# Delta rule and experts as one stage, in the order of image pairs

## The chip, the cores and the metric

The kernel runs on the eight cores of one Trainium2 chip. The 32 images are split over the cores, four to a core, and every core runs the same program with all of the weights. No core talks to another. The time is device microseconds of the slowest core; lower is better. Engines are named as the profile names them: PE (TensorE matmul), PEld (its weight loads), DVE (VectorE), ACT (ScalarE), POOL (GpSimd), SP (SyncE, which here only issues DMAs).

## What is computed

Per image h is 256 tokens of 256 channels. There are 16 heads of 16 channels. Everything is float32 except one fp8/bf16 projection of the first block.

```python
h = edge(x)                                  # gray image, 3x3 filters
h = h + feature_attention(layernorm(h))      # causal, 16 heads
h = h + fp8_linear(layernorm(h))
# from here on: the two parts that the change rearranges
x1 = layernorm(h)
q, k, v = silu(short_conv(x1 @ Wq.T)), ...   # 4-tap causal convolution
beta = sigmoid(x1 @ Wb.T);  q, k = l2norm(q), l2norm(k)
for t in range(256):                         # delta rule, per head
    v_new = (v[t] - k[t] @ S) * beta[t]
    S = S + outer(k[t], v_new)
    o[t] = (q[t] * 16**-0.5) @ S
h = h + (rmsnorm(o) * o_norm_w) @ Wo.T
p = softmax(layernorm(h) @ router);  gate = p where rank < 2 else 0
h = h + sum_e gate[e] * (gelu(layernorm(h) @ w_in[e] + b_in[e]) @ w_out[e] + b_out[e])   # 8 experts
```

## The kernel before, in words

The program of a core is three blocks, one after the other: `front`, `delta_rule`, `back`. Each block has its own instruction lists, one for each engine, and a block begins when all engines have left the one before (about 311.9 us and 503.5 us of the profiled execution).

**front** takes the four images one behind the other through everything up to q, k, v and beta. Its last round already prepares the delta rule of images 0 and 1 (`GramPath`): squares and their sums for the norms (`squares`, `head_sums`, `sums_out`, `norm`, `weights`), k and v turned to tokens (`turn_kv`, `k_tokens`, `weigh`), and the products k k^T of the 32-token chunks (`gram` on PE, `kk_out` on DVE). For the gram, k is first copied once for each of the 8 heads of a half with all other heads zeroed (`one_head_scalar`, `one_head_pool`, `one_head_vector`), so that one matmul over 128 rows gives 8 heads: 16 matmuls of 256 columns an image.

**delta_rule** works in chunks of 32 tokens. For each image the matrix of a chunk is inverted by forward substitution: 31 steps of a multiply (L1485) and a subtract (L1490) on lanes of all 128 partitions, sizes (i+1)(31-i), from 31 up to 256 and down to 31. The data take the way over DRAM: kk stored (L307), spread over the lanes (`spread`, L1498), substituted, stored (`store`, L1504) and placed as block-diagonal inverses (`place`, L1518). In `before` DVE substitutes images 0, 2 and 3, each half a substitution behind the other (`LAG` 16), and POOL substitutes image 1 beside it. Meanwhile PE and ACT form q k^T (`scores`, L1787: 8 matmuls of 512 columns an image, each with a one-head copy of q by ACT, L1696, and an evacuation, L1703); POOL masks them (L1557), after the last substitution step of DVE. Then come w and v (`apply`, L1809, letters W and V; their other half of heads is added by DVE, w and v, L1596; T and t turn v back to tokens). The scan runs over 8 chunks with a pair of images at once: 14 steps, in turn `update` (PE L1850) with `new_state` (DVE L1624), and `predict` (PE L1834) with `new_u` (DVE L1619). Each waits for the other engine. The strings `BESIDE` and `LAST` say which other work each engine does behind each step: letters of one word list, which PE, ACT and DVE all walk through, each taking its own letters. W/V of images 2 and 3 lie beside scan 0, the outputs O of images 0 and 1 beside scan 1, then `LAST` has the remaining outputs, norms, and the lead-in of image 0's experts.

**back** runs the experts: 8 for each of 4 images. Expert e is `up` (PE L2192, letter U in the new kernel), gelu on ACT (L2137), `down` (PE L2201, letter D) and `add` on DVE (L2096, letter A; two instructions of 256 elements). `up` is issued one expert ahead, and two PSUM buffers each lie between the engines. The lead-in of the next image (projection `Wo`, residual, layernorm, transpose, logits, gates) lies among the experts of the image before.

Of the kernel before, what the change touches and what calls it, by code (L numbers as in the profile page):

```python
# [63 lines left out]
def tower(nc, x, scharr, taps, ident, causal, first, parity, place, same_head, head_sum, w_qkv, b_qkv, w_out, b_out,  # L64
# [5 lines left out]
    with ExitStack() as ctx:  # L70
# [20 lines left out]
        wide = [sb(f"one_head_then_expert_weights{i}", [P, E * CT * C]) for i in range(2)]  # L91
        wo_h2 = sb("m_wo_and_h2", [P, 4, C])
        tiles = dict(first=sb("m_first", [P, E, E]), nw=sb("m_nw", [P, 1]),
                     wr=sb("m_wr", [P, CT, E]), bi=sb("m_bi", [P, E, CT]), bd=sb("m_bd", [E, C]),
                     wo=wo_h2[:, 0:CT, :], h2=wo_h2[:, CT:CT + NT, :],
                     wi=wide[0][:, :].rearrange("p (e c n) -> p e c n", e=E, c=CT),
                     wd=wide[1][:, :].rearrange("p (e c n) -> p e c n", e=E, c=CT))
# [3 lines left out]
                 (tiles["wo"], w1_o.rearrange("(c p) n -> p c n", p=P)), (tiles["h2"], image(h_dram, 0))]  # L101
        experts = [(wide[i], w.rearrange("e (c p) n -> p (e c) n", p=P)) for i, w in enumerate((w_in, w_dn))]
        lead = LeadIn(nc, ctx, shared, tiles)
        loads = Loads(small, experts, ctx.enter_context(nc.semaphore("expert_stage_loaded")),
                      ctx.enter_context(nc.semaphore("expert_weights_loaded")))
        delta_rule(nc, NB, shared, banks, path, lead, wide, wo_h2, loads)
        middle.close()
        back(nc, NB, shared, tiles, lead, loads, h_dram, out)


class Loads:

    def __init__(self, small, experts, s_small, s_experts):
        self.small, self.s_small, self.small_done = small, s_small, 16 * len(small)
        self.experts, self.s_experts, self.experts_done = experts, s_experts, 16 * len(experts)

    def wait(self, eng):
        eng.wait_ge(self.s_small, self.small_done)  # L120
        eng.wait_ge(self.s_experts, self.experts_done)
# [2171 lines left out]
```

## Time and profile before

| | us |
|---|---|
| median of 3 runs of the kernel | 642.16 (641.8 to 662.79) |
| the profiled execution | 639.91 |
| its span on the slowest core (core 0) | 638.1 |
| spans of the eight cores | 629.1 to 638.1 |
| mean granted TensorE clock, core by core | 0.822 to 0.849 |

| busy on core 0 | us | share |
|---|---|---|
| PE | 477.1 | 75% |
| DVE | 382.5 | 60% |
| ACT | 196.9 | 31% |
| POOL | 172.5 | 27% |

The span is that of core 0; 1.8 us lie between it and the time of the same execution. A share is a mean over stages that differ: each stage has to be read by itself. A granted clock of 1.00 stands for 2.4 GHz and 0.50 for 1.2 GHz; a stage between them ran partly at one level and partly at the other.

### The profile page before, as it was taken

How to read it: one execution, taken by the hardware profiler on the slowest of the kernel's cores; microseconds unless marked ns; L12 is line 12 of the kernel's file. 1: busy time of each engine (PE TensorE's matmuls, PEld its weight loads, DVE VectorE, ACT ScalarE, POOL GpSimd, SP SyncE). 2: the span in 40 equal slices, each digit the busy share in tenths (PEclk: the TensorE clock that was granted, in tenths of full speed). 3: DMA queues.
4: the chain of work that ended last, by engine and by line, in shares of the span. 5: the costliest groups of instructions: out<-in, count | busy, mean ns of one | idle time of the engine just before them, and what ended most of it. 6: DMA issues, size and time to landing. Idle time of an engine off the chain costs nothing. (4 is left out here: it accounts for less than half of the span.)

```text
span 638.1 us, 8452 instructions; the slowest of 8 cores (629.1 to 638.1 us)
## 1 busy us (share of the span) xinstructions
PE 477.1 (75%) x3300; PEld 345.0 (54%) x3300; DVE 382.5 (60%) x843; ACT 196.9 (31%) x341; POOL 172.5 (27%) x194
## 2 busy tenths in 40 slices
PE   1568768679867757865473852778899699999997
PEld 0335445446545545544342411457677488888885
DVE  6243655854877397287969999965354334343422
ACT  0125114422602441235462980300011322323121
POOL 0201000307125311415239680049900201010100
PEclk9976567889966976786767995959987699999999
DMA  5502001000000000001232045431800000100000
GB/s 167 137 2 50 1 0 52 2 16 2 2 1 16 1 1 17 1 0 50 33 67 66 20 51 120 79 68 34 243 23 1 16 18 2 33 1 17 0 17 16
DMA packets 52440, 23.05 MB, mean 36 GB/s; under 512 B 38943, under 2 KB 50737, under 8 KB 52401
## 3 DMA queue, kind: packets, MB, share of 16 engines
q1 hardware_dynamic: 52180, 22.46, 14.2%
q8 instruction: 26, 0.43, 0.3%
q14 instruction: 13, 0.11, 0.1%
q10 hardware_dynamic: 221, 0.06, 0.0%
HBM read 16.22 MB, written 6.29 MB: 35 GB/s over the span
## 5 line engine op out<-in xcount | busy, mean ns | idle before, releaser
L2192 PE MATMUL m_pH<-lanes_then_lead_in,head_then_expert_weights 128*128 128x256 f32 x256 | 62.9, 390 | 0.0
L54 POOL TENSOR_TENSOR idle_pool<-idle_pool 1x1 f32<-1x1 f32 x14 | 5.1, 367 | 211.4 <-DVE ln_mv L791 209.8
L2096 DVE SCALAR_TENSOR_TENSOR m_acc<-m_pY,m_gate,m_acc 128x256 f32<-128x256 f32 x56 | 24.5, 480 | 59.7 <-PE m_pY L2201 59.7
L2201 PE MATMUL m_pY<-head_then_expert_weights,m_hid 128*128 128x256 f32 x256 | 60.3, 379 | 0.0
L825 DVE TENSOR_TENSOR att<-p_b,causal 128x768 f32<-128x768 f32 x32 | 30.5, 952 | 41.0 <-PE p_b L1197 41.0
L2192 PEld LDWEIGHTS m_pH<-lanes_then_lead_in,head_then_expert_weights 128*128 128x128 f32 x256 | 48.8, 195 | 7.7 <-issue 1.3
L2137 ACT ACTIVATE m_hid<-m_pH,m_bi 128x256 f32<-128x256 f32 x64 | 26.8, 469 | 82.7 <-PE m_pH L2192 82.7
L2201 PEld LDWEIGHTS m_pY<-head_then_expert_weights,m_hid 128*128 128x128 f32 x256 | 48.4, 190 | 6.5
L1197 PE MATMUL p_b<-feats 64*128 64x256 f32 (+1 forms) x256 | 41.3, 458 | 13.2 <-DVE att L825 12.8
L1557 POOL TENSOR_TENSOR d_qk_causal<-d_qk_causal,causal 128x512 f32<-128x512 f32 x32 | 39.3, 1293 | 42.7 <-DVE m_wo_and_h L1490 42.7
L1197 PEld LDWEIGHTS p_b<-feats 64*128 64x128 f32 x256 | 30.0, 253 | 29.1 <-DVE att L825 16.4
L1211 PE MATMUL p_c<-att,vv 128*32 128x128 f32 x384 | 19.6, 358 | 29.8 <-DVE att L825 29.8
L1787 PE MATMUL p_pair<-head_then_expert_weights,qkv_of_images 128*128 128x512 f32 x44 | 27.1, 726 | 19.5 <-ACT d_qk_causal L1703 17.5
L1167 PE MATMUL p_pair<-gray,band 66*64 66x256 f32 x192 | 30.0, 478 | 13.3 <-DVE gray L731 13.3
L1211 PEld LDWEIGHTS p_c<-att,vv 128*32 128x32 f32 x384 | 13.1, 140 | 34.0 <-DVE att L825 33.4
L1167 PEld LDWEIGHTS p_pair<-gray,band 66*64 66x64 f32 x192 | 16.3, 170 | 24.9 <-DVE gray L731 13.3
L1327 PE MATMUL p_pair<-xT,w 128*128 128x256 f32 x96 | 27.0, 441 | 0.7 <-ACT xT L1108 0.7
L1696 ACT ACTIVATE head_then_expert_weights<-qkv_of_images,head_sum 128x256 f32<-128x256 f32 x64 | 26.4, 501 | 0.0
L1047 ACT ACTIVATE fsq<-p_a,sqscale 128x1024 f32<-128x1024 f32 x16 | 17.8, 1113 | 25.5 <-PE p_a L1180 25.5
L1485 POOL TENSOR_TENSOR d_lane_products<-d_lane_y,lanes_then_lead_in 128x31 f32<-128x31 f32 (+15 forms) x31 | 21.6, 698 | 14.2 <-DMA lanes_then_lead_in<-scr_lanes_k 12.0
L1787 PEld LDWEIGHTS p_pair<-head_then_expert_weights,qkv_of_images 128*128 128x128 f32 x44 | 8.6, 218 | 30.8 <-ACT d_qk_causal L1703 16.5
L909 DVE SCALAR_TENSOR_TENSOR yc<-raw,cwh,yc 128x256 f32<-128x256 f32 x54 | 24.1, 514 | 0.0
(269 smaller groups left out, 994.1 us busy)
## 6 DMA issues: line engine op xcount, KB each, us to landing
head_then_expert_weights<-in_w_in SPq DMA_DIRECT2D x1, 2048.0 KB, 10.4
head_then_expert_weights<-in_w_dn SPq DMA_DIRECT2D x1, 2048.0 KB, 15.9
xin<-in_x SPq DMA_DIRECT2D x12, 132.0 KB
xin<-in_x SPq DMA_DIRECT2D x24, 65.0 KB
scr_lanes_k<-d_kk_of_chunks SPq DMA_DIRECT2D x3, 512.0 KB, 2.6
scr_h<-h SPq DMA_DIRECT2D x4, 256.0 KB, 2.1
lanes_then_lead_in<-scr_lanes_k SPq DMA_DIRECT2D x8, 128.0 KB, 3.4
d_inverse_wide<-scr_lanes_y SPq DMA_DIRECT2D x8, 128.0 KB, 3.5
```

The source lines that it names most:

```text
L825: nc.vector.tensor_tensor(att[:, w % 2, :, :], psc[:, :, 0:T + P], causal[:, :].unsqueeze(1).to_broadcast([P, 2, T + P]), ALU.mult).then_i ...
L1167: last = mm(pf[j * TR:(j + 1) * TR, f, i * C:(i + 1) * C], band[:, dx, f, :], gray[:, 2 * i + j, dx:dx + C], start=(dx == 0), stop=(dx == 2))
L1197: last = mm(psc[:, i, cols], feats[rows, 1, PAIR_OF[w], keys], feats[rows, 0, PAIR_OF[w], queries], start=True, stop=True)
L1211: last = mm(ppv[VW * i:VW * i + VW, z % 2, dst], vv[:, a, h, :], att[:, i // 2, i % 2, cols], start=first, stop=end)
L1327: last = mm(pf[:, r % 2, o * T:(o + 1) * T], w1[:, k, (2 * r + o) * P:(2 * r + o + 1) * P], xT3[:, k, :], start=(k == 0), stop=(k == CT - 1))
L1557: TT(heads, heads, causal[:, 0:P].unsqueeze(1).to_broadcast([P, GH, P]), ALU.mult).then_inc(s_mq, 1)
L1696: last = A(q_head[:, c, h, :], q[n][:, c, :], ACT.Copy, scale=head_sum[:, h:h + 1])
L1787: mm(p_g[m % GB][:, :], k[n][:, c, half], q_head[:, c, h:h + GH, half], start=True, stop=True).then_inc(s_g, 1)
L2096: last = nc.vector.scalar_tensor_tensor(acc[:, t, :], pY[e % 2][:, t, :], gate[parity][:, t, e:e + 1], (acc if e else h3[parity])[:, t, :] ...
L2137: last = A(hid[:, e % 2, c, :], pH[e % 2][:, c, :], ACT.Gelu_apprx_tanh, bias=bi[:, e, c:c + 1])
L2192: last = mm(pH[e % 2][:, f, :], wi[:, e, c, f * P:(f + 1) * P], xT[parity][:, c, :], start=(c == 0), stop=(c == CT - 1))
L2201: last = mm(pY[e % 2][:, t, :], hid[:, e % 2, c, t * P:(t + 1) * P], wd[:, e, c, :], start=(c == 0), stop=(c == CT - 1))
```

## The change

`delta_rule` and `back` become one block, `tail`, in which the four images go in pairs. DVE substitutes images 0 and 1 (image 1 eight steps behind), POOL substitutes nothing. W, V, T and scan 0 of the first pair follow, then the outputs, the lead-in and the experts of images 0 and 1. The substitution of images 2 and 3 is cut into 66 half steps, letter z on DVE (a half step is one multiply, or one subtract, of both images): 14 lie beside the last seven steps of scan 0, 8 in `LEAD[0]`, 44 among the first eleven experts. W, V, T of the second pair and steps 0 to 5 of scan 1 lie among experts 11 to 15; steps 6 to 13 (`GAP`) and `LEAD[1]` follow with no expert beside them, then the 16 experts of images 2 and 3.

```diff
-        ON_VECTOR = [n for n in range(NB) if n != ON_POOL];  LAG = (STEPS + 1) // 2
-        BESIDE = ("W20 W21,W22 W23,V20 V21 w2,V22,V23,W30 v2,W31 T2,W32 t2,W33,V30 w3,V31,V32 V33,v3,T3 t3",
-                  "O04 O00,O01,O02,O03,O14 O10 e0,O11 K0,O12 n0,O13,q0,e1 R0,K1 r0 n1,,q1,R1 r1")
-        LAST = "m0 O24 O20 O21 O22 O23 e2 P0 a0 K2 O34 O30 O31 O32 O33 n2 q2 e3 l0 K3 R2 X0 r2 x0 n3 q3 R3 r3"
+    LAG0, LAG1 = 8, 2
+        BESIDE_SCAN = ",,,,,,,O04 z z,O00 z z,O01 z z,O14 z z,O10 z z,O11 z z,z z"
+        LEAD = ("O02 O03 e0 K0 z n0 z O12 O13 e1 q0 z H2 j2 R0 r0 P0 z a0 K1 z n1 l0 X0 x0 z q1 L0 z m0 z R1 r1 H3 j3",
+                "O24 O20 O21 O22 O23 e2 K2 n2 O34 O30 O31 O32 O33 q2 R2 r2 P2 e3 a2 K3 n3 l2 X2 x2 q3 L2 m2 R3 r3")
+        GAP = ("s6 p2 F20 f20,s7 F21 f21,s8 F22 f22,s9 F23 f23 p3,s10 F30 f30,s11 F31 f31,s12 F32 f32,s13 F33 f33")
+        BESIDE_EXPERT = ("z|z c0 z,z|G0 g0 B0 b0,z z|P1 a1 z z,z z|l1 X1 x1 z z,z z|L1 m1 z z,z z|c1 z z,"
+                         "z z|G1 g1 B1 b1 z z,z z|z z,"
+                         "z z z|z z,z z z|z z,z z z|z z z,|W2 w2 V2 v2,T2 t2 W3 w3|V3 v3 T3 t3,s0|s1,s2|s3,s4|s5,"
+                         "|c2,|G2 g2 B2 b2,|P3 a3,|l3 X3 x3,|L3 m3,|c3,|G3 g3 B3 b3,|,|,|,|,|,|,|,|,|")
+        PLAN = works("W0 w0 V0 v0 W1 w1 T0 t0 V1 v1 T1 t1")
+        ...                                  # scan 0, LEAD[0], then for each expert m:
+                PLAN += [("U", *divmod(m + 1, E))]
+            PLAN += works(between_) + [("D", *divmod(m, E))] + works(behind)
+            if m % (2 * E):
+                PLAN += [("A", *divmod(m - 1, E))]
```

PE, ACT, DVE and POOL all walk this one list in order. Before it, DVE does:

```diff
             path.sums_out(dve, 1)
             path.weights(dve, 1)
-            path.weigh(dve, 1)
             path.kk_out(dve, 1, kk)
-            nc.vector.memset(inv[0][:, :, :], 0.0).then_inc(s_clear, 1)
+            between = {slot: (step, dve, n, *to) for slot, step, n, *to in (
+                (0, path.sums_out, 2), (1, path.weights, 2), (2, path.kk_out, 2, kk),
+                (4, path.sums_out, 3), (5, path.weights, 3), (7, path.kk_out, 3, kk),
+                (10, path.weigh, 0), (15, path.weigh, 1))}
+            for slot in range(LAG0 + STEPS):
+                substitute(0, slot, LAG0, multiply)
+                substitute(0, slot, LAG0, subtract)
```

The waits between experts are as before: `down` of expert m waits for the `add` of m-2, which the list places at the end of segment m-1.

```diff
+            def down(n, e):
+                m = n * E + e
+                pe.wait_ge(s_hid, m + 1)
+                if m >= 2:
+                    pe.wait_ge(s_acc, m - 1)
```

No one-head copies are made. `gram` and q k^T take 32-row slices of k and q, where ACT zeroes the even or the odd heads (`by_parity`, `q_by_parity`: two copies an image). q k^T of the first pair is evacuated by ACT and masked by POOL, that of the second pair is evacuated and masked by DVE in one instruction of 1024 elements. There are four `fill`s an image, of four matmuls of 32 rows and 256 columns each:

```diff
+                for r in range(QUADS):
+                    heads = slice(r * 2 * D, (r + 1) * 2 * D)
+                    last = self.nc.tensor.matmul(self.p_gram[r][i * CH:(i + 1) * CH, cols], self.k[n][heads, c, chunk],
+                                                 k_par[heads, c, :, chunk], start=True, stop=True)
+            def fill(n, f):
...
+                        last = mm(pair[:, i, a * T:(a + 1) * T], k[n][heads, c, half], q_par[heads, c, :, half],
+            def filled(n, f):
+                TT(of_fill(n, f).rearrange("p i a k t -> p (i a k) t"),
+                   pair[:, :, :].rearrange("p i (m t) -> p (i m) t", t=P),
+                   causal[:, 0:P].unsqueeze(1).to_broadcast([P, 4 * NT, P]), ALU.mult).then_inc(s_mq2, 1)
```

A gram is now 64 matmuls of 64 columns an image. `apply` sums even and odd heads in PSUM, so w and v need one ACT copy each and no DVE instruction. `weigh` is four DVE instructions instead of two. The bias of the experts is added to h3 ahead of them (`biased`, b) instead of to the sum at the end. POOL clears both inverses, masks, and does the layernorm power and the router's exponentials. SP's queue, in order: `spread(0)`, kk 1 stored, `spread(1)`, kk 2 and 3 stored, the small weights, `load(0)`, the expert weights; `store(0)`, `place(0)`, `spread(2)`, `store(1)`, `place(1)`, `spread(3)`; `load(1)`, `load(2)`, `leave(0)`; `store(2)`, `place(2)`, `store(3)`, `place(3)`; `load(3)` and the other three `leave`s.

(`spread(2)` and `spread(3)` wait for the lanes of images 0 and 1 to be done; `leave` stores an image of the output.)

## Rows read from the trace of the kernel before

**Rows 1.** Busy time by stage, core 0, from the end of front:

```profile
311.90:325.00 13.10, 5.92 (x21) 4.75 (x22) 11.77 (x15) 8.31 (x16) 4.77 (x8) 0.50 0.45 87
325.00:355.40 30.40, 18.33 (x113) 10.16 (x111) 25.18 (x54) 15.80 (x36) 20.19 (x32) 0.75 0.27 50
355.40:387.20 31.80, 17.88 (x46) 6.80 (x38) 31.77 (x65) 25.22 (x59) 23.23 (x31) 0.91 0.23 36
387.20:424.10 36.90, 20.35 (x286) 12.64 (x286) 35.82 (x100) 5.63 (x9) 0.00 (x1) 0.73 0.40 86
424.10:455.00 30.90, 27.40 (x379) 22.43 (x378) 13.75 (x20) 2.75 (x4) 30.90 (x26) 0.92 0.39 90
455.00:485.90 30.90, 27.29 (x265) 21.96 (x264) 14.61 (x24) 3.62 (x7) 8.46 (x9) 0.80 0.31 99
485.90:505.50 19.60, 13.39 (x183) 11.76 (x181) 7.57 (x18) 7.71 (x13) 1.27 (x4) 0.85 0.03 6
505.50:634.00 128.50, 128.48 (x597) 110.13 (x596) 45.81 (x145) 31.31 (x74) 14.86 (x13) 0.98 0.04 12
```

**Rows 2.** Chain that ended last, in order of time, one piece:

```profile
513.58 1.73 PE m_pY L2201 x8
```

**Rows 3.** Timeline of DVE at the start of delta_rule:

```profile
311.93 4.87 DVE L210 TENSOR_SCALAR head_then_expert_weights<-qkv_of_images,head_sum 128x512 f32<-128x512 f32 x4 [0.31 <-PEq L430]
...
321.63 3.47 DVE L1670 MEMSET d_inverse_wide<- 128x4096 f32 x1 [0.80 <-issue]
325.02 0.13 DVE L1485 TENSOR_TENSOR d_lane_products<-lanes_then_lead_in 128x31 f32<-128x31 f32 x1
```

**Rows 4.** Timeline of DVE in the substitution, beside POOL (first row) and alone:

```profile
350.92 1.01 DVE L1485 TENSOR_TENSOR d_lane_products<-lanes_then_lead_in 128x252 f32<-128x252 f32 x1
...
388.25 0.59 DVE L1485 TENSOR_TENSOR d_lane_products<-d_states_at_half,beta_of_images 128x255 f32<-128x255 f32 x1
...
407.51 0.63 DVE L1485 TENSOR_TENSOR d_lane_products<-m_wo_and_h,d_squares 128x256 f32<-128x256 f32 x1
```

**Rows 5.** Timeline of PE, single groups at either level of the clock:

```profile
317.41 3.58 PE L282 MATMUL p_c<-head_sum,d_squares 128*128 128x8 f32 x16
...
333.72 1.93 PE L299 MATMUL p_b<-head_then_expert_weights,qkv_of_images 128*32 128x256 f32 x32
...
339.41 1.02 PE L1787 MATMUL p_pair<-head_then_expert_weights,qkv_of_images 128*128 128x512 f32 x2
...
394.93 1.11 PE L1809 MATMUL p_b<-d_inverse_wide,g_ak_and_bv 128*32 128x128 f32 x16 [15.93 <-DMA d_inverse_wide<-scr_lanes_y]
...
404.70 2.02 PE L1809 MATMUL p_pair<-d_inverse_wide,g_ak_and_bv 128*32 128x128 f32 x64 [0.69 <-ACT d_qk_causal L1703]
```

**Rows 6.** Issues of SP's queue behind the first substitution:

```profile
386.82 0.34 SPq L1504 DMA_DIRECT2D scr_lanes_y<-lanes_then_lead_in  x1
389.51 2.45 SPq L1518 DMA_DIRECT2D d_inverse_wide<-scr_lanes_y  x4
```

**Rows 7.** Timeline of DVE in the scans: first and last of scan 0:

```profile
424.19 0.69 DVE L1624 TENSOR_TENSOR d_state<-p_a,same_head 128x512 f32<-128x512 f32 x1 [0.17 <-PE p_a L1850]
...
451.62 0.69 DVE L1619 TENSOR_TENSOR qkv_of_images<-qkv_of_images,p_c 32x512 f32<-32x512 f32 x1 [0.49 <-PE p_c L1834]
```

**Rows 8.** Timeline of PE in scan 1, the same update at both clock levels:

```profile
470.61 1.15 PE L1850 MATMUL p_a<-qkv_of_images,g_k_tok 32*128 32x128 f32 x8 [0.28 <-DVE qkv_of_images L1619]
...
474.60 2.07 PE L1850 MATMUL p_a<-qkv_of_images,g_k_tok 32*128 32x128 f32 x8
```

**Rows 9.** Timeline of POOL, the masks:

```profile
424.10 39.30 POOL L1557 TENSOR_TENSOR d_qk_causal<-d_qk_causal,causal 128x512 f32<-128x512 f32 x32 [42.73 <-DVE m_wo_and_h L1490]
```

**Rows 10.** Groups by line from 311 us: adds; evacuations and gelu's table load:

```profile
L2096 DVE SCALAR_TENSOR_TENSOR m_acc<-m_pY,m_gate,m_acc 128x256 f32<-128x256 f32 x56 | 24.5, 480 | 59.7 <-PE m_pY L2201 59.7
...
L1703 ACT ACTIVATE d_qk_causal<-p_pair 128x512 f32<-128x512 f32 x22 | 12.4, 590 | 19.6 <-PE p_pair L1787 19.6
...
L2137 ACT ACT_TABLE_LOAD x1 | 1.3, 1283 | 0.0
```

More of the change, by code:

```diff
@@ L100, in tower @@
                  (tiles["bi"], b_in.rearrange("e (c p) -> p e c", p=P)), (tiles["bd"], b_dn),
[L101 to L121, printed above, removed]
+                 (tiles["wo"], w1_o.rearrange("(c p) n -> p c n", p=P))]
+        experts = [(tiles[t][:, :, :, :].rearrange("p e c n -> p (e c n)"), w.rearrange("e (c p) n -> p (e c) n", p=P))
+                   for t, w in (("wi", w_in), ("wd", w_dn))]
+        tail(nc, NB, shared, banks, path, small, experts, h_dram, out, tiles)
 class GramPath:
@@ L1683, in _ @@
                     do(*of)
-            for what, *of in REST:
+            DO = {"t": v_tokens, "s": scan, "e": o_ready, "n": o_var, "q": o_normed, "j": weigh, "f": filled,
+                  "a": residual, "l": normed, "m": less_max, "c": gates, "b": biased, "A": add, "z": beside}
+            loaded = False
+            for what, *of in PLAN:
+                if what == "a" and not loaded:
+                    dve.wait_ge(s_small, 16 * len(small))
+                    loaded = True
                 if what in DO:
                     DO[what](*of)
+            assert next(half_slots) == 2 * (STEPS + LAG1)
         @block.scalar
@@ L1747, in _, with hidden @@
+            def hidden(n, e):
+                m = n * E + e
+                sc.wait_ge(s_hp, m + 1)
+                if m >= 2:
+                    sc.wait_ge(s_yp, m - 1)
+                for c in range(CT):
+                    last = A(hid[:, e % 2, c, :], pH[e % 2][:, c, :], ACT.Gelu_apprx_tanh, bias=bi[:, e, c:c + 1])
+                last.then_inc(s_hid, 1)
+            path.norm(sc, 1)
             path.squares(sc, 2, sq)
-            path.norm(sc, 1)
-            path.one_head_scalar(sc, 2, k_head)
@@ L1927, in output @@
                     carried(n)
[L1928 to L1942 removed]
+                    return
@@ new lines, in _ @@
+            path.head_sums(pe, 2, sq)
+            path.gram(pe, 2, k_par)
+            path.turn_kv(pe, 0)
+            path.head_sums(pe, 3, sq)
+            path.gram(pe, 3, k_par)
+            pe.wait_ge(path.s_akv, 1)
+            path.turn_kv(pe, 1)
+            for n in range(2):
+                for f in range(FILLS):
+                    fill(n, f)
+            DO = {"W": apply_w, "V": apply_v, "T": turn_v, "s": scan, "O": output, "K": o_tokens, "R": turn_o,
+                  "H": turn_kv, "F": fill, "P": project, "X": turn_x, "L": logits, "G": turn_gates, "B": bias,
+                  "U": up, "D": down}
```

1237 lines of the change are left out of this document (542 added, 695 removed).

## The prediction, made before the changed kernel ran

> **What bounds the kernel now.** I read the busy time by stage first, from the end of front on [rows 1]. Each row has start and end, length, busy time of PE, its loads, DVE, ACT and POOL with counts, the granted clock and the DMA share. Four kinds of stage are to be seen. From 311.9 to 424.1 DVE is full (the last two rows: 31.77 of 31.8, 35.82 of 36.9 us) and PE at about half: the substitution. From 424.1 to 485.9, the two scans, neither is full (DVE 14 of 30.9): each step waits for the other engine. From 485.9 to 505.5 both are light: the norms and the lead-in, a chain. From 505.5 to 634 PE is full, 128.48 of 128.5 at clock 0.98, DVE at 36%: the experts. The chain that ended last shows the unit of that stage, 1.73 us for an `up` or a `down` [rows 2], 3.46 for an expert; with lead-in and bias matmuls an expert takes 128.5/32 = 4.02.
>
> So the tail is a DVE stage of 112 us, a latency stage of 81 us and a PE stage of 128.5 us, in series. The change lets parts of the first lie beside the third. The question is what it pays: DVE is strictly in order, and in the new list the adds that PE needs stand behind the half steps z.
>
> **Start and first pair.** The 4.87 us of one-head copies and the memset of 3.47 leave DVE, which began to substitute at 325.0 [rows 3]. It can begin when the lanes are there: four issues from 311.9, by about 317. But slots 0, 2, 4 and 7 now hold sums and kk of images 2 and 3, for which PE must do `head_sums` (3.58 us at the low clock) and the gram. The old gram overlaps 32 instructions of 256 columns in 1.93 us, 60 ns each [rows 5]; the new one has 128 (each matmul is two instructions) of 64 columns. No row shows that form. At a quarter of the columns it is 15 ns each, 1.9 us; at the old 60 ns each, 7.7 us. I take 4 (about 30 ns), at which DVE waits some 9 us in all in slots 0 to 7: bounds 4 and 15. Front's own gram lies beside DVE and costs nothing up to 6 us.
>
> One image on DVE alone costs 19.5 us: between 388.25 and 407.51, image 2 did its steps 16 to 30 and image 3 its steps 0 to 14, less one foreign instruction of 0.7 [rows 4], plus one step of about 1. Beside POOL a multiply of 252 elements took 1.01 us, alone one of 255 took 0.59 [rows 4]; as POOL substitutes no more, the low price holds throughout. Pair 0 is then 39 us of steps, 8 for sums, weights, kk and weighs, 9 of waits: 317 + 56 = 373. This stage ends 51 us before the old one, with half of the images done.
>
> **To the scan.** Old pitch: store issued 386.82, place 389.51, first W 394.93, 8.1 us [rows 5, 6]. SP now puts `place(0)` and `spread(2)` (2.4 us each) ahead of `store(1)`; image 0 is done 5 us before image 1. W1 can start 10 us after the substitution's end, then W and V at 2.0 each [rows 5], T and three copies at 0.7 to 0.8: 7. Scan 0 begins at 390. The two qk fills, 8 of (0.9 PE + 1.1 ACT for twice the 512 elements of [rows 10] + 0.3), are done by 366, under the substitution; price without cover 18. POOL's masks are 39.3 us for four images [rows 9], so 20 for the pair, 373 to 393; the outputs need them from step 8 on, 12 us later.
>
> **Scan 0.** Old: 424.19 to 452.3, 28 us for 14 steps, at 0.92 with W and V beside it [rows 1, 7]. An update is 1.15 us at the high clock, 2.07 at the low [rows 8]. Nothing lies beside steps 0 to 6 now; sparse PE work let the clock fall in scan 1 [rows 8]. All low is 14 × (2.0 + 0.75) = 38.5. I take 34. The z of steps 7 to 13 are at most 1.2 us a step and lie beside PE. Scan 0 ends at 424.
>
> **LEAD[0]** is the chain O, even, odd, K, square, reduce, root, norm, R, copy, P, residual, power, norm, X, copy: the old stage of this kind took 19.6 us [rows 1]. Eight z (5.5 us) mostly fill its holes; +1. Expert 0 begins at 444.5.
>
> **Experts 0 to 10.** PE needs 11 × 4.02 = 44. DVE needs the remaining 22 slots of z, 28.5 us (two images at 39, less 10.5 for the slots done), plus its own expert work, 45.81/4 × 11/8 = 15.7 [rows 1]: 44 too. Equal loads do not overlap perfectly here. `down` of m waits for add m-2, which stands behind the z of segment m-1, while DVE in turn stands before P1, L1, B0, B1, the first add and the store of image 0's output. Walking the list with 0.8 to 1.7 us for a pair of z, 0.8 for an add [rows 10] and 1.73 for `up` and `down`, I find five waits of DVE on PE of 1 to 3 us, 10 in all, and j3 ahead: 58.5. Bounds: 44 (perfect), 70 (every wait double). Experts 0 to 10 end at 503.
>
> **W to step 5 of scan 1.** Image 2 is done 1.5 us before that end, so W2 starts 6.5 after it, while PE has two experts' halves for 3.5; `place(3)` lands 12 after it. W, V, T of both with U13, D12, U14: step 0 at 527 (24 us). Six steps between halves of experts, 2.7 each: 543. All else that DVE did for W and V is gone (eight instructions), but it was not on the path.
>
> **GAP.** Eight steps, each with a fill (0.9 us: 1.02 for two 512-column instructions [rows 5] is the same streaming) and a masked evacuation of 1024 elements, by rows of 512 elements at 0.69 [rows 7] some 1.35. DVE does 0.69 + 1.35, PE 1.15 + 0.9; the cycle is 2.5 us at the high clock, 4.0 at the low. 20 us: 563. No expert lies beside it.
>
> **LEAD[1]**: 19.5 again: 582.5. **Experts 16 to 31**: half of 128.5 is 64.3, less the bias sums' 1: 63. To the span's end 3.4 (old 4.1, less a bias add of 0.7): 649.
>
> ScalarE now goes from Sqrt to gelu and back once more, two loads of 1.28 us [rows 10]; both can run while ACT waits for PE. The Trainium skill (ScalarE: Activation LUTs, What ACT_TABLE_LOAD costs) counts 2.66 us with its drain for every change of set. By the row, uncovered, the sum would be 2.6 us higher, by the page 5.3; the row covers only the load.
>
> **Sum.** Against the old: substitution −51; to U0 71.5 instead of 81.4, −10; experts 0 to 10 +14.5; between them and expert 16 a second serial part of 79.5 less 5 × 3.5 of experts = +62; rest −5. Span 638.1 + 11 = 649. The profiled execution was 639.91 at 638.1, so 651; its time lies 0.35% under the median of the runs shown, and I leave it there. In short: 51 + 10 us gained by halving the substitution, and 62 + 14.5 paid for a second round of place, W, V, scan and lead-in that the old kernel shared between the pairs.
>
> **Rivals.**
>
> *The DVE queue doesn't hold PE.* If the experts 0 to 10 run at PE's pace (44, −14.5) and scan 0 at the high clock (28, −6), the span is 628.5, the time 630; with cheap grams (−4) 626. For it: loads are equal, PE may run one expert ahead, and the old experts never waited. Against: the adds stand behind up to four z, and c, b, P and L make DVE wait. It decides when DVE's waits in that stage sum to under 3 us.
>
> *The clock falls in the sparse parts.* Place: scan 0 and GAP. Old scan 1 went to the low level when only updates and predicts were left [rows 8], and that stage read 0.80 [rows 1]. Scan 0 at the low clock is +4.5, GAP 8 × 4.0 = 32, +12: time 668. Against: GAP has PE busy 2.05 of 2.5 us. It passes the 2% bound (655) when a GAP step takes over 3 us. The Trainium skill (TensorE: Matmul & The Clock Gate, What's actually happening) says "the default state is throttled, and activity releases the throttle"; by that rule, the trace agrees at 470 to 475 us, and this rival is that rule at work.
>
> *Nothing but an exchange:* grams at the low bound, LEAD[0] with z fully hidden, 640: no change within the measurement.
>
> **Chances.** A comparison of this kernel can tell about 2% from no change: 629 and 655. Forecast around 651 (640 to 661): 0.50, of which 0.32 under 655. DVE doesn't hold PE, 630 or less, in part or whole: 0.22, most of it under 629. Low clock, 668: 0.18. Exchange, 640 or a little under: 0.10. Faster 0.18, within 2% 0.46, slower 0.36. The range is 627 to 668.
>
> **What would show it.** DVE alone in the substitution, ending near 373, with waits on PE in its first eight slots. Scan 0 from 390 in 34 us. PE idle before D in experts 2 to 10, released by DVE's adds; the first 16 experts at over 5 us each up to the eleventh. PE idle some 4 us ahead of W2, on a DMA. Then 40 us (GAP, LEAD[1]) with no expert. The last 16 experts in 63 us. The prediction is wrong if front itself moves (its gram over 6 us), if the z hide wholly, or if the clock in GAP reads under 0.8.

## The result, and the profile after

| | before | after |
|---|---|---|
| median, us | 641.98 | 675.22 (673.7 to 678.62) |
| ratio to before, 95% interval | | 1.0535 [1.0478, 1.0591]: slower |
| profiled execution, its span | 639.91, 638.1 | 673.7, 671.1 (core 4) |
| spans of the cores | 629.1 to 638.1 | 661.1 to 671.1 |
| busy, slowest core: PE, DVE, ACT, POOL | 477, 383, 197, 173 | 492, 378, 163, 104 |

The forecast was 651, range 627 to 668: too low by 24 us and outside the range. A ratio is one of means, not of the medians above. Ratios and mean spans leave out executions marked as slow (among them four of the five of combo, for which only the profiled one is left, and two of the four of gap_dense1), while the traces of add_first and gap_dense1 are of such an execution. Busy time by stage of the changed kernel, core 4 (columns as in [rows 1]):

```profile
310.10:367.30 57.20, 29.88 (x372) 21.98 (x372) 52.09 (x162) 17.66 (x26) 10.23 (x11) 0.53 0.57 145
367.30:389.70 22.40, 13.11 (x265) 11.19 (x265) 1.38 (x2) 2.95 (x5) 19.56 (x10) 0.68 0.60 105
389.70:424.30 34.60, 27.33 (x194) 21.21 (x194) 13.73 (x34) 0.00 (x0) 0.00 (x0) 0.70 0.00 0
424.30:447.20 22.90, 13.92 (x116) 11.45 (x117) 15.82 (x45) 5.79 (x11) 3.33 (x4) 0.77 0.05 13
447.20:510.90 63.70, 53.94 (x226) 42.97 (x225) 47.49 (x146) 12.75 (x29) 6.03 (x5) 0.92 0.05 17
510.90:533.60 22.70, 18.81 (x298) 15.73 (x297) 2.17 (x4) 4.06 (x8) 0.00 (x0) 0.85 0.41 71
533.60:550.00 16.40, 14.91 (x83) 11.38 (x82) 7.52 (x14) 2.89 (x6) 0.00 (x0) 1.00 0.00 1
550.00:578.80 28.80, 27.29 (x134) 20.33 (x135) 15.02 (x17) 1.33 (x2) 0.00 (x0) 0.54 0.00 1
578.80:600.00 21.20, 14.14 (x177) 11.89 (x177) 8.02 (x21) 5.37 (x9) 1.34 (x4) 0.82 0.09 26
600.00:667.60 67.60, 64.08 (x289) 53.76 (x288) 21.32 (x66) 16.72 (x37) 6.61 (x5) 0.97 0.01 4
```

Line by line these are: first pair substituted; place, W, V, T; scan 0; `LEAD[0]`; experts 0 to 10; W2 to t3; steps 0 to 5 of scan 1; GAP; `LEAD[1]`; experts 16 to 31. The eighth line is the one to stop at: in GAP PE is busy 27.29 of 28.8 us, nearly as full as in the last stage, and its granted clock is 0.54 (0.54 to 0.70 in the same window of the other cores, whose scan 1 took 37.8 to 42.0 us). Timeline of PE inside GAP:

```profile
556.90 2.07 PE L1813 MATMUL p_pair<-d_q_by_parity,qkv_of_images 32*128 32x256 f32 x8 [0.59 <-DVE d_qk_causal L1577]
558.91 1.91 PE L1868 MATMUL p_d<-d_state,qkv_of_images 128*32 128x128 f32 x8
```

A fill takes 2.07 us and a predict 1.91, against some 1.1 each at the high clock; a step is 3.6 us, and PE hardly waits. The high busy share is itself in part a result of the low clock, as the same matmuls last nearly twice as long. The second reading is the experts beside the half steps (PE, same core):

```profile
464.68 1.89 PE L2015 MATMUL p_a<-m_xT,m_wi 128*128 128x256 f32 x8
469.21 2.40 PE L2028 MATMUL p_b<-m_wd,beta_of_images 128*128 128x256 f32 x8 [2.64 <-DVE m_acc L1665]
...
487.11 3.21 PE L2028 MATMUL p_b<-m_wd,beta_of_images 128*128 128x256 f32 x8 [2.75 <-DVE m_acc L1665]
```

A `down` waits for an add behind z, and after the waits of 2.64 and 2.75 us the matmuls ran partly at the low clock (2.40 and 3.21 us instead of 1.89); after waits of 1.24 us they took 1.97. The waits of PE from 447 to 511, by releaser (total, times, longest), are:

```profile
PE p_b L2028 <- DVE m_acc L1665: 8.7, 5, 2.8
PE p_pair L2000 <- ACT m_gateT L1757: 0.9, 2, 0.5
```

### The profile page after: what moved, and what is told of

Its sections match the earlier page's. It is cut to its first block, busy times and chain, and to the rows that moved or that the text cites. A ratio compares the mean times of both kernels' runs of the same rounds, so it can differ in the third digit from the quotient of the medians.

```text
span 671.1 us, 9240 instructions; the slowest of 8 cores (661.1 to 671.1 us)
## 1 busy us (share of the span) xinstructions
PE 491.9 (73%) x3748; PEld 365.4 (54%) x3748; DVE 377.8 (56%) x912; ACT 162.7 (24%) x251; POOL 104.3 (16%) x103
## 4 chain that ended last, share of the span: by engine, by line
PE 28%; DVE 14%; DMA 4%; issue 3%; SPq 2%; ACT 2%; POOL 1%; POOLq 0%; DVEq 0%; ACTq 0%
PE p_b L2028 6%; PE p_a L2015 6%; DVE d_lane_products L1498 4%; PE p_d L1868 3%; DVE d_lane_y L1503 3%; PE p_c L1886 3%; PE p_pair L1813 2%; DMA scr_lanes_y<-d_lane_y 1%; DMA d_inverse_wide<-scr_lanes_y 1%; DVE m_acc L1665 1%; SPq L1376 1%; SPq L1394 1%; DVE qkv_of_images L1533 1%; PE p_a L1823 1%; PE p_c L1823 1%
## 5 line engine op out<-in xcount | busy, mean ns | idle before, releaser
L2028 PE MATMUL p_b<-m_wd,beta_of_images 128*128 128x256 f32 x256 | 63.2, 392 | 11.4 <-DVE m_acc L1665 10.3
L2015 PE MATMUL p_a<-m_xT,m_wi 128*128 128x256 f32 x256 | 65.1, 401 | 0.0
L2028 PEld LDWEIGHTS p_b<-m_wd,beta_of_images 128*128 128x128 f32 x256 | 48.1, 193 | 22.1 <-issue 9.0
L2015 PEld LDWEIGHTS p_a<-m_xT,m_wi 128*128 128x128 f32 x256 | 50.9, 203 | 8.8 <-issue 1.7
L682 DVE TENSOR_TENSOR att<-p_b,causal 128x768 f32<-128x768 f32 x32 | 30.4, 951 | 41.6 <-PE p_b L1050 41.6
L1498 DVE TENSOR_TENSOR d_lane_products<-d_lane_y,d_lane_k 128x31 f32<-128x31 f32 (+15 forms) x124 | 51.8, 450 | 2.8 <-DMA d_lane_k<-scr_lanes_k 2.3
L1050 PE MATMUL p_b<-feats 64*128 64x256 f32 (+1 forms) x256 | 41.6, 461 | 13.2 <-DVE att L682 12.8
L1765 ACT ACTIVATE beta_of_images<-p_a,m_bi 128x256 f32<-128x256 f32 x64 | 26.8, 470 | 90.6 <-PE p_a L2015 90.6
L1813 PE MATMUL p_pair<-d_q_by_parity,qkv_of_images 32*128 32x256 f32 x128 | 32.3, 650 | 17.2 <-ACT d_qk_causal L1706 7.2
L1503 DVE TENSOR_TENSOR d_lane_y<-d_lane_y,d_lane_products 128x31 f32<-128x31 f32 (+15 forms) x124 | 37.1, 332 | 0.7
L1665 DVE SCALAR_TENSOR_TENSOR m_acc<-p_b,m_gate,m_acc 128x256 f32<-128x256 f32 x56 | 24.3, 475 | 18.2 <-PE p_b L2028 18.0
L1813 PEld LDWEIGHTS p_pair<-d_q_by_parity,qkv_of_images 32*128 32x128 f32 x128 | 19.2, 311 | 26.4 <-issue 20.5
L1064 PEld LDWEIGHTS p_c<-att,vv 128*32 128x32 f32 x384 | 13.5, 144 | 35.0 <-DVE att L682 34.4
L1179 PEld LDWEIGHTS p_pair<-xT,w 128*128 128x128 f32 x96 | 21.7, 233 | 6.0 <-ACT xT L962 1.1
```

The source lines that it names most:

```text
L682: nc.vector.tensor_tensor(att[:, w % 2, :, :], psc[:, :, 0:T + P], causal[:, :].unsqueeze(1).to_broadcast([P, 2, T + P]), ALU.mult).then_i ...
L1050: last = mm(psc[:, i, cols], feats[rows, 1, PAIR_OF[w], keys], feats[rows, 0, PAIR_OF[w], queries], start=True, stop=True)
L1064: last = mm(ppv[VW * i:VW * i + VW, z % 2, dst], vv[:, a, h, :], att[:, i // 2, i % 2, cols], start=first, stop=end)
L1179: last = mm(pf[:, r % 2, o * T:(o + 1) * T], w1[:, k, (2 * r + o) * P:(2 * r + o + 1) * P], xT3[:, k, :], start=(k == 0), stop=(k == CT - 1))
L1498: TT(prod, column, row, ALU.mult).then_inc(s_inv[n], 1)
L1503: TT(behind, behind, prod, ALU.subtract).then_inc(s_inv[n], 1)
```

## The experiments

The cores of one execution differ in when their clock rises or falls, by 10 us in the span of the changed kernel and 13 in after_again (the same kernel once more, on the chip of gap_dense1, scan_dense and all_beside), and the kernel's time is that of the slowest. So beside the ratio the table has the span as a mean over the eight cores (of all timed executions that count in the ratio), and, from PE's timeline of each core in the profiled execution and again as means over the cores, the length of scan 0, the first `up` (U0), U0 to W2, the length of scan 1, and U0 to the end of the last `down`.

| kernel | ratio to before [95%] | mean span | scan 0 | U0 at | U0 to W2 | scan 1 | U0 to end |
|---|---|---|---|---|---|---|---|
| changed kernel | 1.0535 [1.0478, 1.0591] | 667.7 | 34.4 | 446.4 | 68.5 | 39.6 | 216.5 |
| after_again | 1.0569 [1.0549, 1.0589] | 670.3 | 35.2 | 448.7 | 68.5 | 39.9 | 216.7 |
| gap_dense | 1.0391 [1.0349, 1.0434] | 668.1 | 35.1 | 449.3 | 68.7 | 41.3 | 217.3 |
| gap_dense1 | 1.0619 [1.0548, 1.069] | 664.8 | 34.9 | 449.9 | 68.5 | 39.0 | 213.3 |
| scan_dense | 1.0425 [1.035, 1.0499] | 661.4 | 29.2 | 441.7 | 67.6 | 39.9 | 216.3 |
| gap_bare | 1.0558 [1.0533, 1.0583] | 677.2 | 34.7 | 446.1 | 68.3 | 51.6 | 227.4 |
| add_first | 1.0362 [1.0327, 1.0396] | 663.1 | 34.7 | 447.8 | 64.3 | 39.2 | 215.3 |
| z_in_scan | 1.0248 [1.021, 1.0286] | 656.4 | 35.2 | 449.2 | 51.4 | 45.9 | 204.6 |
| combo | | 649.5 | 31.6 | 446.7 | 48.5 | 45.1 | 199.2 |
| all_beside | 1.026 [1.0241, 1.0279] | 651.1 | 38.4 | 462.4 | 6.7 | 51.1 | 185.5 |
| all_beside2 | 1.0103 [1.0069, 1.0137] | 640.6 | 42.2 | 451.4 | 6.6 | 51.1 | 184.0 |
| all_beside3 | 0.9916 [0.99, 0.9932] | 631.9 | 41.6 | 451.6 | 6.7 | 50.9 | 176.0 |

gap_dense, gap_bare, add_first and z_in_scan ran on one chip, on which before took 648.61 us; on the others it took 641.1 to 642.0. The mean span of before was only 2.8 us longer there (639.9 against 637.1), so their ratios come out about 1% low, and I compare the mean spans: 669 for the changed kernel (of 667.7 and 670.3). The changed kernel itself did not run on that chip, so a difference of 3 us or less between kernels of different chips says nothing.

### Is GAP slow because of what PE is given?

**gap_dense** and **gap_dense1**: three matmuls, or one, more per step.

```diff
-GAP = "s6 p2 F20 f20,s7 F21 f21, ..."
+GAP = "s6 p2 F20 Y3 f20,s7 F21 Y3 f21, ..."      # gap_dense1: Y1
+def dense(count):
+    pe.wait_ge(s_hid, 2 * E)
+    for i in range(count):
+        mm(pH[0][:, i % CT, :], wi[:, 0, i % CT, 0:P], xT[1][:, i % CT, :], start=True, stop=True)
```

> Behind each of the eight fills of GAP PE does three more matmuls of 128 rows, 128 x 256 columns, in the form of an expert's up (0.22 us each at the high clock, 0.43 at the low); their results are not used, all else is computed. Theory: the 28.8 us of GAP are the low clock (granted 0.54 in this stage of the changed kernel), and PE falls to it because the 32-row matmuls of updates, predicts and fills count for little. Then dense work keeps the clock high, a step is 1.1 + 0.9 + 0.65 on PE and 2.0 on DVE beside it, about 2.9 us, GAP 23, and the time falls by 5 us to about 670 although work is added. Rival: the level has nothing to do with what PE is given. Then each step grows by 3 x 0.43 = 1.3 us less what fills idle time, GAP is 37 and the time 683.

> As gap_dense, with one added dense matmul of 256 columns (0.43 us at the high clock) behind each fill of GAP instead of three. With three, the clock stayed at 1.00 through GAP and a step took 3.5 us, all of it PE work. Theory (it is what PE does in GAP that decides the level): the clock stays high, PE has 1.1 + 0.9 + 0.43 = 2.4 us a step, a step takes 2.6 us, GAP 21 instead of 28.8, the time 8 us under that of the changed kernel. Rival (one matmul is too little): the clock falls as before, a step is 3.65 + 0.87 = 4.5 less idle, GAP 34 and the time 5 us over.

Stages of gap_dense, core 7 (GAP and `LEAD[1]`); then GAP of gap_dense1 on core 0 and on core 1, and a step of it on core 0:

```profile
554.60:583.00 28.40, 28.39 (x192) 21.35 (x196) 15.11 (x16) 1.34 (x2) 0.00 (x0) 1.00 0.00 1
583.00:602.05 19.05, 11.99 (x173) 10.20 (x165) 8.00 (x20) 5.38 (x9) 1.32 (x4) 0.85 0.12 30
```

```profile
554.00:571.60 17.60, 17.60 (x124) 12.15 (x120) 13.02 (x14) 1.34 (x2) 0.00 (x0) 1.00 0.00 1
...
554.00:571.60 17.60, 17.60 (x66) 11.62 (x65) 6.74 (x8) 1.33 (x2) 0.00 (x0) 0.50 0.00 0
```

```profile
559.42 0.70 PE L2022 MATMUL p_a<-m_xT,m_wi 128*128 128x256 f32 x2
560.05 1.06 PE L1868 MATMUL p_d<-d_state,qkv_of_images 128*32 128x128 f32 x8
561.04 1.13 PE L1813 MATMUL p_pair<-d_q_by_parity,qkv_of_images 32*128 32x256 f32 x8
562.11 0.70 PE L2022 MATMUL p_a<-m_xT,m_wi 128*128 128x256 f32 x2
```

With three added matmuls (1.3 us a step, six instructions; I had written half of that) GAP ran at 1.00 on all eight cores and took 28.4 us on the profiled one, as long as without them on the slowest core of the changed kernel; the 5 us that I expected to gain did not come. With one, a step is 2.7 us on core 0 (559.42 to 562.11), 0.2 less than the forecast's 2.5 plus the 0.43 of the addition. Scan 1 took 35.5 us on six cores and 49.3 on cores 1 and 7. These two came into GAP at the high level and fell in its second step, with the added matmul in place (core 1):

```profile
552.18 0.70 PE L2022 MATMUL p_a<-m_xT,m_wi 128*128 128x256 f32 x2
552.81 1.69 PE L1868 MATMUL p_d<-d_states_at_half,qkv_of_images 128*32 128x128 f32 x8
554.43 2.08 PE L1813 MATMUL p_pair<-d_q_by_parity,qkv_of_images 32*128 32x256 f32 x8
```

From there on they carried the addition as a load. In gap_dense 10 us of added work cost 1.5 us in scan 1 (41.3 on every core, against 39.6 and 39.9 in the mean) and nothing in the mean span (668.1 against 669). So the level in GAP follows what PE is given there, which the rival denied; but one added matmul is no safe remedy. The mean span fell by 4 to 5 us (of two executions only), the time is that of the slowest core, and the ratio is no better than the changed kernel's. I had forecast 8 us less.

**scan_dense**: the same in the seven bare steps of scan 0.

```diff
-BESIDE_SCAN = ",,,,,,,O04 z z, ..."
+BESIDE_SCAN = "Y1,Y1,Y1,Y1,Y1,Y1,Y1,O04 z z, ..."
+        mm(p_vt[0][:, i % 2 * T:(i % 2 + 1) * T], ident[:, :], causal[:, 0:T], start=True, stop=True)
```

> The same test in the other scan: one dense matmul of 128 rows and 256 columns, result unused, behind each of steps 0 to 6 of scan 0, where PE waits for DVE after every step. In the changed kernel these seven steps take 2.75 us each at the low clock (scan 0 34.6 us). Theory: if it is the sparse work that lets the clock fall, it stays high from W1 and V1 on, a step takes 1.1 + 0.43 + 0.7 = 2.0 us at most, scan 0 falls to 29 and the time by 5 us. Rival (waits on DVE after each step let it fall whatever lies between): each step stays at the low level, 2.75 to 3.2 us, and the time rises by 0 to 3 us.

Scan 0 on core 0 of scan_dense, and on core 3 of after_again:

```profile
390.20:418.60 28.40, 26.33 (x208) 19.08 (x208) 13.08 (x34) 0.00 (x0) 0.00 (x0) 0.94 0.00 1
```

```profile
392.00:426.50 34.50, 27.49 (x194) 21.32 (x194) 13.47 (x34) 0.00 (x0) 0.00 (x0) 0.70 0.00 1
```

Six of eight cores did scan 0 in 28.1 to 28.4 us, the high-clock bound of the forecast; two (6 and 7) took 32.3. U0 came 7 us sooner in the mean, and the mean span is 8 us shorter. On these six cores the theory holds at a second place: work without a result was worth more than it cost. all_beside2 below shows a scan where it was not.

**gap_bare**: the opposite, GAP without its fills.

```diff
-GAP = "s6 p2 F20 f20,s7 F21 f21, ..."
-    ...,s0|s1,s2|s3,s4|s5,
+GAP = "s6,s7,s8,s9,s10,s11,s12,s13"
+    ...,s0 p2 F20 f20|s1 F21 f21,s2 F22 f22|s3 F23 f23 p3,s4 F30 f30 F31 f31|s5 F32 f32 F33 f33,
```

> The eight fills of images 2 and 3 move from GAP beside experts 13 to 15, where PE runs at the high clock; GAP keeps its eight scan steps. Theory (PE is the bound of GAP, at the low clock): a step is 1.95 + 0.75 = 2.7 us, GAP 21.6 instead of 28.8, the fills cost 8 x 0.9 less the idle gaps of PE there, 5 us, time 2 to 3 us less, 672. If the fills themselves had kept the clock from falling earlier, it would be no better than that; if the bare steps run at the high clock, GAP is 14.4 and the time 665.

```profile
532.30:562.00 29.70, 27.02 (x139) 19.15 (x138) 15.04 (x21) 4.23 (x8) 0.00 (x0) 0.83 0.00 1
562.00:586.00 24.00, 17.21 (x72) 13.18 (x72) 7.19 (x10) 0.00 (x0) 0.00 (x0) 0.53 0.00 1
```

The bare steps took 2.75 us each at 0.53, as the theory said; but the six steps with fills beside the experts took 29.7 us instead of 16.4: two fills in a row wait 1.42 us for DVE's evacuation, and in the last segment the clock fell there too (a `down` of 3.78 us at 555). Scan 1 grew from 39.9 to 51.6 us, the mean span by 8. A miss: moving work out of a low stretch only helps if the place it goes to stays dense.

### Does DVE's queue hold PE?

**add_first**: the adds ahead of the half steps.

```diff
+            early = 2 <= m <= 10
+            if early:
+                PLAN += [("A", *divmod(m - 1, E))]
             PLAN += works(between_) + [("D", *divmod(m, E))] + works(behind)
-            if m % (2 * E):
+            if m % (2 * E) and not early:
                 PLAN += [("A", *divmod(m - 1, E))]
```

> In segments 2 to 10 the add of expert m-1 stands ahead of the half steps z instead of behind them, in DVE's order. Theory (the queue of DVE holds PE): the five waits of down on the add, 8.7 us in the changed kernel, go, and the low clock that follows three of them too; experts 0 to 10 take 55 instead of 63.7 us, time 667. Rival (DVE's own load is the bound, 47.5 us busy in that stage with waits on PE): the half steps end no sooner, W2 still waits for place(2), and the time is within 2 us of 675.

Waits of PE in experts 0 to 10, core 0:

```profile
PE p_pair L1983 <- DVE m_xn L1604: 3.2, 1, 3.2
PE p_pair L2003 <- ACT m_gateT L1760: 0.9, 2, 0.5
PE p_b L2031 <- DVE m_acc L1668: 0.9, 1, 0.9
```

8.7 us of waits on the add (7.9 on core 0 of the changed kernel) became 0.9; but 3.2 of them came back as a wait on the layernorm of image 1, which now stands behind more z. U0 to W2 fell by 4.2 us, the mean span by 6. So the queue did hold PE, and it was worth 4 us in that stage, not 9. What else sets its length is not shown; DVE was busy 47.4 of the 63.7 us behind U0 on core 0, so it was not full either.

### How much is the second serial part?

**z_in_scan**: 16 half steps go into the idle time of scan 0, and the second pair moves up by three experts.

```diff
-BESIDE_SCAN = ",,,,,,,O04 z z, ..."
+BESIDE_SCAN = "z z,z z,z z,z z,z z,z z z,z z z,O04 z z, ..."
-    z z z|z z,z z z|z z,z z z|z z z,|W2 w2 V2 v2,T2 t2 W3 w3|V3 v3 T3 t3,s0|s1,s2|s3,s4|s5,
+    |W2 w2 V2 v2,T2 t2 W3 w3|V3 v3 T3 t3,s0|s1,s2|s3,s4|s5,
+    s6 p2 F20 f20|s7 F21 f21,s8 F22 f22|s9 F23 f23 p3,s10 F30 f30|s11 F31 f31,
-GAP = "s6 p2 F20 f20, ... ,s13 F33 f33"
+GAP = "s12 F32 f32,s13 F33 f33"
```

> Sixteen half steps z move from experts 7 to 10 into steps 0 to 6 of scan 0, where DVE is idle for 2 us a step; everything behind the substitution (W2 to step 11 of scan 1) moves up by three experts, so that only two of the eight steps of GAP have no expert beside them. The store of the first output stands behind place(3) in SP's queue. Theory: GAP falls from 28.8 to 7, six steps with their fills cost 6 x 2.0 us of PE at the high clock beside experts, scan 0 grows by 1 to 2 us: -22 + 12 - 2, time 663. Rival (the last steps are a chain of latencies, which experts only stretch): scan steps beside experts take 2.7 us each plus the fill, nothing is gained, 673 to 676.

The order of SP's issues changed with it, as said above. The mean span fell by 13 us, 11 of it between U0 and the end of scan 1 (114.1 us against 124.9 in after_again). Scan 0 did not grow at all (35.2 in both): the half steps put into idle time of DVE were free here. Of the single changes it is the largest.

**combo**: z_in_scan, add_first in segments 2 to 7 and the seven matmuls of scan_dense together.

```diff
+BESIDE_SCAN = "Y1 z z,Y1 z z,Y1 z z,Y1 z z,Y1 z z,Y1 z z z,Y1 z z z,O04 z z, ..."
+            early = 2 <= m <= 7
```

> z_in_scan, with the adds ahead of the half steps in segments 2 to 7 (as add_first) and one dense matmul behind steps 0 to 6 of scan 0 (as scan_dense). By the medians over the cores z_in_scan ended 10 us before the changed kernel, scan_dense reached U0 9 us sooner and kept 4 of them at the end, add_first kept 3. Theory (the three are separate losses and add up): 677 - 10 - 6 - 3 = 658 on that chip, 1.026 of before at most, with U0 at 441. Rival (they overlap: the half steps in scan 0 take the idle time that the high clock would have removed, and DVE's adds no longer matter): 663, as z_in_scan alone.

655.95 us. Its mean span is 20 us under the changed kernel's, where 13, 8 and 6 would sum to 27: this looks like mostly separate losses, but it is one execution. Scan 0 is where it falls short (31.6, against 29.2 in scan_dense).

### All of the second pair beside experts

**all_beside** gives images 2 and 3 lanes of their own and empties the experts of half steps.

```diff
+        lane_k += [square(k_par...), square(xn_acc...)]
+        lane_y += [square(xT_both...), square(q_par...)]
-PLAN = works("W0 w0 V0 v0 W1 w1 T0 t0 V1 v1 T1 t1")
+PLAN = works("W0 w0 V0 v0 " + 24 * "z " + "W1 w1 T0 t0 V1 v1 z z z T1 t1")
+BESIDE_SCAN = 14 steps with "z z" each;  LEAD[0] has the last 11 z ahead of a0
+BESIDE_EXPERT = "|c0 W2 w2,|G0 g0 B0 b0 V2 v2,T2 t2|P1 a1 W3 w3,V3 v3|l1 X1 x1 T3 t3,s0|L1 m1 s1,s2|c1 s3,"
+                "s4|G1 g1 B1 b1 s5,s6 p2 F20 f20|s7 F21 f21, ... ,s12 F32 f32|s13 F33 f33,"
+                "O24 O20 O21|O22 O23 e2,K2 n2|O34 O30 O31 O32 O33 q2,R2 r2|P2 e3 a2,K3 n3|l2 X2 x2 q3,L2 m2|R3 r3,"
```

> The lanes of images 2 and 3 get room of their own (where h3, xT, xn with acc and q by parity come to lie later), are loaded in the first substitution, and 24 half steps z run in the hole of DVE between the first substitution and t0, 3 between t0 and t1, 28 beside scan 0 and 11 in LEAD[0]: none is left among the experts. W2 to step 13 of scan 1 lie beside experts 0 to 10, LEAD[1] beside 11 to 15. Theory (the loss is the second serial part and DVE's queue; both are hidden once the half steps are done by U0): after U0 PE has 128.5 us of experts and 40 of the second pair, 168 in all; scan 0 grows by 5 us, U0 at 452, the end at 626, about 6.5% under the changed kernel and 2% under before. Rival (POOL's masks slow DVE in the hole, the scan steps stretch the experts by waits in both directions, and the sparse steps take the clock down with them): U0 at 458 and 185 us behind it, 646, no better than before.

658.05 us: 19 less than after_again and 16.5 more than before, over the 626 of the theory and over the 646 of the rival too. From U0 on it took the rival's 185 us, and U0 came at 462.4, later than the rival's 458. The experts and the second pair together behaved as wanted, but scan 0 began 10 us late. DVE and POOL in the hole:

```profile
367.64 0.22 DVE L1507 TENSOR_TENSOR m_xT_both<-m_xT_both,d_lane_products 128x60 f32<-128x60 f32 x1
367.89 2.32 DVE L1502 TENSOR_TENSOR d_lane_products<-m_xT_both,d_k_by_parity_then_h 128x87 f32<-128x87 f32 x1
370.14 2.37 DVE L1502 TENSOR_TENSOR d_lane_products<-d_q_by_parity,m_xn_and_acc 128x31 f32<-128x31 f32 x1
...
386.53 0.38 DVE L1502 TENSOR_TENSOR d_lane_products<-m_xT_both,d_k_by_parity_then_h 128x135 f32<-128x135 f32 x1
```

```profile
367.72 18.82 POOL L1458 TENSOR_TENSOR d_qk_causal<-d_qk_causal,causal 128x1024 f32<-128x1024 f32 x8
```

Eight masks of 2.35 us, and between them eight DVE instructions of 2.3 to 2.5 us whatever their size.

**all_beside2**: the masks on DVE, 16 half steps ahead of them, a dense matmul behind steps 0 to 6.

```diff
-            for f in range(FILLS): mask(0, f)        # POOL, and mask(1, f)
+PLAN = works("W0 w0 V0 v0 " + 16 * "z " + "M00 M01 ... M13 W1 w1 ...")      # M on DVE
```

> all_beside, but POOL masks nothing: DVE does the eight masks itself (SBUF to SBUF, 1024 elements, about 1.1 us each) in its hole behind 16 half steps, and one dense matmul lies behind steps 0 to 6 of scan 0; the later steps of scan 0 carry three half steps. In all_beside every DVE instruction, however small (31 to 112 elements), took 2.3 to 2.5 us while POOL's masks of 2.4 us ran (367 to 386 us), so that 8 instructions took the hole and t0 came 11 us late. Theory (DVE and POOL take turns, a whole instruction each): the half steps in the hole take 0.2 to 0.6 us again, t0 is at 386, scan 0 starts at 390 instead of 400, U0 at 452 instead of 462, time 648 and 1.01 of before. Rival (those long instructions have another cause, the DMA traffic of place into SBUF or PE's reads): they stay at 2.4 us, and U0 is at 465 or later, with 9 us more of masks on DVE.

DVE in the hole of all_beside2:

```profile
373.64 0.35 DVE L1496 TENSOR_TENSOR m_xT_both<-m_xT_both,d_lane_products 128x192 f32<-128x192 f32 x1
373.90 0.32 DVE L1496 TENSOR_TENSOR d_q_by_parity<-d_q_by_parity,d_lane_products 128x156 f32<-128x156 f32 x1
374.14 9.16 DVE L1570 TENSOR_TENSOR d_qk_causal<-d_qk_causal,causal 128x1024 f32<-128x1024 f32 x8
```

The half steps cost 0.2 to 0.5 us each again and a mask 1.15 on DVE. POOL's masks and the long instructions went together, so the rival (DMA traffic or PE's reads) is out. Scan 0 started at 385.1 in the mean (400.4 in all_beside) and U0 came at 451.4, as expected; 646.57 us, 1.0103 of before. But 4 us were lost again in scan 0 itself, 42.2 us against 38.4. On core 6:

```profile
385.00:427.00 42.00, 35.01 (x188) 24.55 (x192) 32.80 (x73) 0.00 (x0) 0.00 (x0) 0.66 0.00 1
```

```profile
388.58 1.91 PE L1891 MATMUL p_c<-qkv_of_images,g_k_tok 32*128 32x128 f32 x8
390.42 1.22 PE L2027 MATMUL p_b<-causal,ident 128*128 128x256 f32 x2
391.57 1.92 PE L1873 MATMUL p_d<-d_state,qkv_of_images 128*32 128x128 f32 x8
```

The scan began at the low level and its first seven steps stayed there, 3.0 us each, with the same dense matmul as in scan_dense (granted 0.63 to 0.70 on the eight cores). Here it was only a load; the later steps also carry a half step more than in all_beside.

**all_beside3**: adds first, no dense matmuls, U16 ahead of D15.

```diff
-BESIDE_SCAN = "Y1 z z,Y1 z z, ..."
+BESIDE_SCAN = "z z,z z, ..."
+            early = m and m not in (1, 2 * E + 1)
-            if m + 1 == 2 * E:  ...  # expert 15 by itself
```

> all_beside2 without the seven dense matmuls in scan 0, with the add of expert m-1 ahead of all else in its segment (but for the first of an image pair), and with expert 16's up issued ahead of expert 15's down like every other. In all_beside2 the steps 0 to 6 of scan 0 took 3.0 us each on the profiled core, at the low clock with the dense matmul as pure load; DVE, with two half steps a step, needs 2.6. PE waited 4.0 us for adds and restarted at U16. Theory (each of these is a loss of its own): scan 0 -2 us, adds and the low clock behind them -4, U16 -1.5: 639 to 641, 0.99 to 1.00 of before, the first version of the pair order that is not slower. Rival (without the dense matmuls more cores fall to the low clock in scan 0, and the first U of each lead-in waits elsewhere): 646 as all_beside2.

```profile
480.00:532.00 52.00, 50.47 (x333) 39.00 (x321) 25.14 (x48) 9.50 (x20) 2.90 (x1) 1.00 0.02 6
532.00:565.00 33.00, 31.47 (x282) 26.13 (x282) 13.95 (x30) 12.32 (x22) 1.09 (x3) 1.00 0.03 9
565.00:633.00 68.00, 63.28 (x301) 53.81 (x299) 24.81 (x75) 16.35 (x37) 6.88 (x5) 1.00 0.04 12
```

635.48 us against 641.23, 0.9916 [0.99, 0.9932]: by 0.8% the first version in the order of pairs that is faster than before, which is clear of the noise but under the 2% at which the forecast calls a kernel faster; it is 6% faster than the changed kernel. On the slowest core PE reads 1.00 in every stage from U0 on but the first (0.91). Scan 0 fell by 0.6 us only, not by the 2 expected; the gain of 8 us lies behind U0, where I had expected 5.5, and the two edits there were not run one by one. U0 to the end of the last `down` took 176.0 us (184.0 in all_beside2, 216.7 in after_again). The last three stages on the slowest core (6) are above.

## Why the prediction was wrong

Spans on core 4 against the steps of the forecast, which ends at 649 where 671.1 was measured:

| step | forecast | measured | off |
|---|---|---|---|
| start of scan 0 | 390 | 389.7 | −0.3 |
| scan 0 | 34 | 34.6 | +0.6 |
| LEAD[0], to U0 | 20.5 | 22.9 | +2.4 |
| U0 to the start of scan 1 | 82.5 | 86.4 | +3.9 |
| steps 0 to 5 | 16 | 16.4 | +0.4 |
| **GAP** | **20** | **28.8** | **+8.8** |
| LEAD[1] | 19.5 | 21.2 | +1.7 |
| experts 16 to 31 | 63 | 67.6 | +4.6 |
| rest | 3.5 | 3.5 | 0 |

- **The step that failed is GAP**: "the cycle is 2.5 us at the high clock, 4.0 at the low. 20 us." The two prices were near: a step took 3.6 us at 0.54, and 2.7 with 0.43 added on a core at 1.00. What was wrong was the choice between them. I argued that PE was busy 2.05 of 2.5 us there, and took a busy PE for one that keeps its clock. It did not keep it, and then was busy 27.29 of 28.8 us at 0.54 without regaining it. This was my second rival, with its deciding point (a step over 3 us) and a price of 12 us; I gave it 0.18. GAP makes 8.8 of the 22.1 us that are missing; the rest is spread over the items below. The Trainium skill (TensorE: Matmul & The Clock Gate, What's actually happening) says that activity releases the throttle; the added matmuls agree (0.54 to 0.70 without; 1.00 with three on all eight cores, with one on six). The falls of the other two, and all_beside2, show that one dense matmul a step is not enough everywhere. What in PE's work decides it, its shape or its gaps, these runs leave open; they show only that the row of the busy time can't be read as one of the clock.
- **The clock in the other places** was +1.7 to +2.7 each where I had none: W2 and V2 took 3.64 and 3.09 us instead of 2.0, U16 with U17 5.47 instead of 3.46, the projection in `LEAD[0]` 3.64 instead of 1.9. Each stands behind a wait or a sparse chain. I had priced the rival only for scan 0 and GAP. Scan 0 itself I took at 34, between the levels, and it was 34.6.
- **DVE holds PE**: right. Five waits of `down` on adds (8.7 us in all) are there, and experts 0 to 10 took 63.7 us where 58.5 were forecast (W2 to t3 then took 22.7 instead of 24). But add_first shows that taking the waits away is worth only 4 us of that stage; what holds the rest is not shown.
- **Experts 16 to 31**: I took half of the old stage, in which PE was busy 128.48 of 128.5 us. Here it was busy 64.08, 1.1 over the 63, with U16 and U17 at the low clock in it, and waited 3.5 us (for an add, for gelu and for the gates). The term was mis-sized by 4.6.
- **Substitution**: the end at 367.3 was 6 us early. The grams took 1.9 and 1.5 us, at the lower bound, and DVE hardly waited in its first slots. It brought nothing: W1 waited for its inverse until 381.2, 14 us behind the end and not 10, as the issues of `place(0)` and `spread(2)` took 2.9 and 4.6 us in SP's queue instead of 2.4 each, and W1 to the scan took 8.5 us instead of 7 (W1 at 3.64, the low clock). The errors of -6, +4 and +1.5 us cancelled: that scan 0 started as forecast was luck.
- **The second serial part** as the main price (+62 in the sum): right in mechanism. z_in_scan took 13 us off by moving three experts beside it; all_beside3 has it wholly beside experts, and this together with the filled holes and the adds in front turned the order of pairs from a loss into a small gain.
- The rival "DVE doesn't hold PE" and the exchange are out: both ask for a GAP at the high clock and for experts at PE's pace.

## What to carry to other kernels

A busy PE is no reason to price a stage at the high clock: here PE was busy for 95% of one and its clock was 0.54. Take the level of a stage of small matmuls in a chain from a row of such a stage, and price both levels where there is none. When a two-part kernel is cut into more rounds, each round pays its serial part again, so find first where the second round's chain will lie, and fill the idle time that is already there (here DVE's 20 us before scan 0, and scan 0 itself) before you put work in front of what PE waits for. An engine's idle hole is only free if no other engine holds it up there: in all_beside eight half steps took the whole hole beside POOL's masks.
